# Second attention in rounds of two heads with projected q and k, and the high half of the 512-key slot from GpSimd

## The chip, the cores and the metric

The kernel runs on the 8 cores of one Trainium2 chip. Each core does the whole first layer for one of the two batch rows and then its own two query tiles (128 rows each) of the second layer; the cores exchange nothing. The metric is the device time in microseconds (us) of the slowest core. "The page" is the profile page of the slowest core (core 3) in one profiled execution. TensorE is PE, VectorE is DVE, ScalarE is ACT, GpSimd is POOL and SyncE, which issues the DMAs, is SP.

## The reference, cut to what matters

```python
x = _layernorm(x + _L0_attn_ref(...)); x = _layernorm(x + _L0_ffn_ref(...))
x = _layernorm(x + _L1_attn_ref(...)); x = _layernorm(x + _L1_ffn_ref(...))

# _L1_attn_ref: 16 heads of 64, causal, s = 1024, x is (2, 1024, 128)
QKV = inputs @ Wqkv_w.T + Wqkv_b
scores = jnp.einsum('bhqd,bhkd->bhqk', Q, K) / math.sqrt(HEAD_DIM) + mask
m = jnp.max(scores, axis=-1, keepdims=True)
z = jnp.exp(scores - m)
S = z / (jnp.sum(z, axis=-1, keepdims=True) + ghost.reshape(1, -1, 1, 1))
A = jnp.einsum('bhqk,bhkd->bhqd', S, V)
return A.transpose(0, 2, 1, 3).reshape(b, s, NHEAD * HEAD_DIM) @ Wo_w.T + Wo_b
```

The kernel keeps nearly float32 precision by splitting each operand into a high part, which PE takes in its faster float32 form, and a low part (the rest), and multiplying three times: low by high, high by low, high by high.

## The kernel before, in words

One list, `PLAN`, sets the order of all work. Every engine walks through the same list and issues only its own share of each step, so an engine's queue is in the order of the list and a waiting instruction holds back all behind it. An `item` is one bank of PSUM (512 float32 a partition) that PE fills (`filled`), ACT copies out as the high part (`hi_done`) and DVE subtracts for the low part (`lo_done`). A ring of banks belongs to each item, and PE waits for the DVE or ACT read of the bank's former user.

The stages are: the first attention (32 rounds, `first_heads`: each takes one pair of heads and two query tiles, a long and a short one), its output projection (`output(0, ...)`), LayerNorm and the quantised feed-forward, LayerNorm, the second attention (`second_heads`), its output, and the last feed-forward.

In the first attention two heads lie on the two halves of the partitions. The matmuls of their scores take 64 rows each and alternate between the halves (line 809, shape 64x512 in the profile).

The second attention before goes head by head. Ahead of it, in `output(0, 2)` and `output(0, 3)`, four items `a` multiply each head's Wq and Wk into one 128 by 128 matrix (`a_all`, line 699) and an item `yb` makes the key-side bias (line 703, `y_bias`). For each head the item `y` is then x times that matrix for the core's 256 query rows, and the scores are `y` against the transposed x itself (`xT_hi`, `xT_lo`), with all 128 partitions as contraction; no k is ever made. A core's two query tiles are two slots: m = 0 looks at 1024 keys (tile `big`), m = 1 at 512 (tile `small`). One head's steps are:

- PE: scores of 1024 (`s2 h 0`), `y` of the next head, the first third of the value products of head h-3, scores of 512, one item `v` (values of one key tile for eight heads), the other two thirds.
- DVE: mask and running minimum of the 1024 (`neg2`, line 1138), low part of `y` (line 1069), `cast2` (the float16 high part of the previous head's 512 exponentials, written as a TENSOR_REDUCE, line 1248), `neg2` of the 512, low part of `v` (line 1077), the division (`norm2h`, lines 1167 to 1169).
- ACT: exponentials of the 1024 twice, once to float16 (line 1006) and once to float32 (line 1007), `v`, exponentials of the 512 once.
- POOL: the float16 low part (line 625), float32 minus high part, for 1024 and for 512 keys.
- SP: a transposing DMA of both parts to `pT_two` (line 545) for the value products (lines 816 to 818).

The items `y`, `v` and `wo` of this stage share one bank, 7 (`SECOND_RING`), apart from the first few.

## Time and profile before

| | us |
|---|---|
| time before, median of 3 runs | 431.65 (429.83 to 434.67) |
| the profiled execution, its own time | 432.84 |
| its span, core 3 | 431.1 (cores: 423.7 to 431.1) |
| PE busy in the span | 336.5 (78%) |
| DVE busy | 297.6 (69%) |
| ACT busy | 284.7 (66%) |
| POOL busy | 223.6 (52%) |
| second attention, from its first transpose of x to its last division | 276.05 to 384.5 |

The shares are averages over stages with different limits. The second attention is a quarter of the span, and what matters in it is the order in which the four engines wait for each other. In the profile, PE's clock is given as a share of full speed (1.00 is 2.4 GHz, 0.50 is 1.2 GHz).

### The profile page before, as it was taken

Reading aid. Unit: us, or ns where it says so; the run is one execution under the profiler, and the core shown is the slowest. Engines: PE = TensorE matmul, PEld = TensorE weight load, DVE = VectorE, ACT = ScalarE, POOL = GpSimd, SP = SyncE. Lnnn points to the kernel's source line nnn. Section 1 sums busy time; section 2 is a strip of 40 time slices with the busy share of each in tenths; the row PEclk is TensorE's granted clock in tenths of the full one; section 3 lists DMA queues with packets and bytes.
Section 4 is the critical chain, followed back from the end, with each engine's and each line's share of the span. In section 5 each row is a group of like instructions: output and inputs, shape, how many; then the busy total and the mean of one; then the engine's idle time right before and its main releaser. Section 6 shows DMA issues by size and latency. Waiting matters only on the chain. (4 is left out here: it accounts for less than half of the span.)

```text
span 431.1 us, 10388 instructions; the slowest of 8 cores (423.7 to 431.1 us)
## 1 busy us (share of the span) xinstructions
PE 336.5 (78%) x3833; PEld 270.9 (63%) x3833; DVE 297.6 (69%) x786; ACT 284.7 (66%) x416; POOL 223.6 (52%) x187
## 2 busy tenths in 40 slices
PE   2776988889888799887779972277999999679583
PEld 1544666667666577666579861255776677468583
DVE  1477898888888879887735757835777777526532
ACT  2469899998989789997841325254777778516332
POOL 3008787897879878998940212004366667610000
PEclk9989899999999989998969995568899999858898
DMA  5324599998999999999999200263588978930000
GB/s 154 86 61 112 127 185 219 217 216 191 198 214 145 193 218 201 225 212 218 171 232 199 74 0 0 55 215 73 116 146 149 148 137 169 171 75 0 2 0 12
DMA packets 214385, 59.62 MB, mean 138 GB/s; under 512 B 203712, under 2 KB 212800, under 8 KB 214336
## 3 DMA queue, kind: packets, MB, share of 16 engines
q1 hardware_dynamic: 214336, 58.96, 73.7%
q8 instruction: 31, 0.51, 0.5%
q14 instruction: 18, 0.15, 0.2%
HBM read 8.48 MB, written 0.13 MB: 20 GB/s over the span
## 5 line engine op out<-in xcount | busy, mean ns | idle before, releaser
L612 POOL TENSOR_TENSOR hl_job<-p_job,hl_job 128x128 f16<-128x128 f32 (+7 forms) x128 | 160.3, 1288 | 35.8 <-DVE hl_job L1259 21.5
L997 ACT ACTIVATE p_job<-p_job,neg_max 128x128 f32<-128x128 f32 (+7 forms) x128 | 92.1, 763 | 0.8 <-DVE neg_max L1124 0.8
L625 POOL TENSOR_TENSOR hl_two<-probs,hl_two 128x1024 f16<-128x1024 f32 (+1 forms) x32 | 52.6, 1653 | 63.7 <-ACT probs L1007 30.8
L1124 DVE CUSTOM_DVE_ANT_0 p_job<-big,mask 128x1024 f32<-128x1024 f32 (+3 forms) x64 | 64.7, 1019 | 11.9 <-PE big L809 11.3
L816 PE MATMUL av<-v_all,pT_job 128*128 128x65 f16 x576 | 61.6, 196 | 11.5 <-DMA pT_job<-hl_job 11.4
L995 ACT ACTIVATE hl_job<-p_job,neg_max 128x1024 f16<-128x1024 f32 (+3 forms) x64 | 62.9, 983 | 10.4 <-DVE neg_max L1124 6.3
L816 PEld LDWEIGHTS av<-v_all,pT_job 128*128 128x128 f16 x576 | 53.8, 98 | 24.6 <-issue 22.6
L817 PE MATMUL av<-v_all,pT_job 128*128 128x64 f16 x576 | 61.3, 197 | 0.0
L818 PE MATMUL av<-v_all,pT_job 128*128 128x65 f16 x576 | 61.1, 195 | 0.0
L818 PEld LDWEIGHTS av<-v_all,pT_job 128*128 128x128 f16 x576 | 54.4, 101 | 0.0
L817 PEld LDWEIGHTS av<-v_all,pT_job 128*128 128x128 f16 x576 | 54.3, 99 | 0.2
L1077 DVE SCALAR_TENSOR_TENSOR v_all<-av,v_scale,v_all 128x512 f16<-128x512 f32 x24 | 17.6, 749 | 23.7 <-ACT v_all L911 22.8
L1007 ACT ACTIVATE probs<-probs,neg_max 128x1024 f32<-128x1024 f32 (+1 forms) x32 | 29.0, 922 | 0.0
L1124 DVE CUSTOM_DVE_ANT_0 p_job<-small,mask 128x128 f32<-128x128 f32 (+3 forms) x64 | 28.6, 484 | 0.4 <-PE small L809 0.3
L809 PE MATMUL small<-k_lo,q_hi 64*128 64x256 f32 (+2 forms) x64 | 13.7, 413 | 19.2 <-DVE k_lo L1039 6.5
L1259 DVE TENSOR_REDUCE hl_job<-p_job 128x128 f16<-128x128 f32 (+3 forms) x64 | 28.0, 479 | 0.5 <-ACT p_job L997 0.5
L816 PE MATMUL av<-v_all,pT_two 128*128 128x65 f16 x192 | 23.2, 203 | 6.4 <-DMA pT_two<-hl_two 4.3
L816 PEld LDWEIGHTS av<-v_all,pT_two 128*128 128x128 f16 x192 | 18.7, 102 | 12.2 <-issue 8.1
L1006 ACT ACTIVATE hl_two<-probs,neg_max 128x1024 f16<-128x1024 f32 x16 | 18.4, 1149 | 9.6 <-DVE neg_max L1138 5.4
L1138 DVE CUSTOM_DVE_ANT_0 probs<-big,slot_mask 128x1024 f32<-128x1024 f32 x16 | 19.5, 1219 | 7.0 <-PE big L653 7.0
L809 PE MATMUL big<-k_lo,q_hi 64*128 64x512 f32 (+2 forms) x128 | 22.5, 430 | 1.6 <-DVE q_lo L1039 1.6
L817 PE MATMUL av<-v_all,pT_two 128*128 128x64 f16 x192 | 23.0, 203 | 0.0
(321 smaller groups left out, 886.2 us busy)
## 6 DMA issues: line engine op xcount, KB each, us to landing
h_nat<-in_L_ffn_h_w SPq DMA_DIRECT2D x2, 1024.0 KB, 9.6
pT_job<-hl_job SPq DMA_TRANSPOSE x64, 5.3
w_qk<-in_L_attn_Wqkv_w SPq DMA_DIRECT2D x2, 512.0 KB, 8.5
w_nat<-in_L_ffn_w_w SPq DMA_DIRECT2D x3, 256.0 KB, 6.1
x_tok<-in_x SPq DMA_DIRECT2D x2, 256.0 KB, 4.4
w_qk<-in_L_attn_wq SPq DMA_DIRECT2D x8, 64.0 KB, 3.9
w_qk<-in_L_attn_wk SPq DMA_DIRECT2D x8, 64.0 KB, 4.4
w_vo<-in_L_attn_wv SPq DMA_DIRECT2D x1, 512.0 KB, 6.8
```

Source lines behind the costliest of these rows:

```text
L612: nc.gpsimd.tensor_tensor(hl_of(n, e)[:, WIDTH + columns.start:WIDTH + columns.stop], p_of(n, e)[:, columns], hl_of(n, e)[:, columns], ALU ...
L625: nc.gpsimd.tensor_tensor(part_of(h, m, 1), probs[:, h % 2, SLOT_KEYS[m]], part_of(h, m, 0), ALU.subtract).then_inc(pl_done, 1)
L809: last = mm((big, small)[size][e][:, lo:lo + cols], wq[side][r, m * P:(m + 1) * P], wk[side][r, lo:lo + cols], start=first, stop=final)
L816: mm(out, ph, v[:, 0:D + 1], start=start, stop=False)
L817: mm(out[:, 0:D], ph, v[:, D + 2:VW], start=False, stop=False)
L818: return mm(out, pl, v[:, 0:D + 1], start=False, stop=stop)
L995: nc.scalar.activation(hl_of(n, e)[:, columns], place, ACT.Exp, scale=-1.0, bias=bias).then_inc(hi_act, 1)
L997: nc.scalar.activation(place, place, ACT.Exp, scale=-1.0, bias=bias).then_inc(exp_done, 1)
L1007: nc.scalar.activation(place, place, ACT.Exp, scale=-1.0, bias=bias).then_inc(exp_done, 1)
L1124: nc.vector.tensor_tensor_reduce(out=p_of(n, e)[:, columns], in0=(big, small)[size][e][:, 0:keys], in1=mask[:, S - keys:S], scale=-SCALE, ...
L1138: nc.vector.tensor_tensor_reduce(out=probs[:, h % 2, SLOT_KEYS[m]], in0=(big, small)[m][h % 2][:, :], in1=masked, scale=-SCALE, scalar=-MA ...
L1259: nc.vector.tensor_reduce(hl_of(n, e)[:, columns], p_of(n, e)[:, columns].unsqueeze(2), AX.X, ALU.max).then_inc(hi_dve, 1)
```

## The change: what it does

The second attention now goes in 8 rounds of two heads, as the first one does. The joined matrices, `y` and the joined bias are gone. Round n makes the projections of pair n+1: `qkw2` (two transposes of weights), `k2` (keys of 1024 tokens for two heads, two items of 512 with the bias added on the way out) and `q2` (the 256 query rows). They use the banks of the short scores (`HEAD_RING`, 4 and 5); the items `v` use banks 6 and 7, in turn with the value products, which now have a bank per round instead of one. The scores are 64-row matmuls of two heads in turn. The value products of a pair follow two rounds later (`SECOND_LAG = 2`) instead of three heads later. `probs`, `hl_two` and `pT_two` have four slots. DVE's `cast2` is gone: GpSimd makes the high part of the 512-key slot by `tensor_copy`, right before its subtraction. Two loads of the bias in columns (`b_qk`) replace two of half their size (`bq_nat`), a GpSimd memset goes.

```diff
-SECOND_RING = [7]
-SECOND_WIDE = [7, 6]
...
+SECOND_LAG = 2
...
+def second_items(p, ring):
+    yield "item", "qkw2", (p,), "AD", ring
+    for half in range(2):
+        yield "item", "k2", (p, half), "AD", ring
+    yield "item", "q2", (p,), "AD", ring
...
 def second_heads():
-    y = lambda h: [("item", "y", (h,), "AD", SECOND_RING)] if h < H else []
-    score = lambda h, m: [("s2", h, m), ("neg2", h, m)]
-    values = lambda h, t: [("av2", h, t)] if h >= 0 else []
-    steps = [("item", "xT", (1, j), "AD", WIDE_RING) for j in range(2)] + [("item", "xsT", (0,), "AD", WIDE_RING)]
-    steps += [("item", "y", (0,), "AD", WIDE_RING), ("heads", 1)]
-    early, late = value_items(1, [0], SECOND_WIDE), value_items(1, [1], SECOND_RING)
-    for i in range(H + SECOND_LAG):
-        h = i - SECOND_LAG
-        fill = early[3 * i:3 * i + 3] if i < SECOND_LAG else late[h:h + 1]
-        if i < H:
-            steps += score(i, 0) + y(i + 1) + values(h, 0) + ([("cast2", i - 1)] if i else [])
-            steps += [("exp2", i, 0)] + values(h, 1) + score(i, 1) + fill + values(h, 2)
-            steps += [("exp2", i, 1)]
+    first = list(second_items(0, WIDE_RING))
+    steps = [("item", "xT", (1, j), "AD", WIDE_RING) for j in range(2)] + [first[1], ("item", "xsT", (0,), "AD", WIDE_RING)]
+    steps += first[2:] + [("heads", 1)]
+    early, late = value_items(1, [0], VALUE_RING), value_items(1, [1], VALUE_RING)
+    for n in range(PAIRS + SECOND_LAG):
+        m = n - SECOND_LAG
+        if n >= PAIRS:
+            if n == PAIRS:
+                steps.append(("hi2", n - 1))
+            steps += [("av2", m, 0), ("av2", m, 1), ("norm2h", m)]
+            continue
+        if n + 1 < PAIRS:
+            items = list(second_items(n + 1, HEAD_RING))
         else:
-            steps += ([("cast2", i - 1)] if i == H else []) + values(h, 0) + values(h, 1) + values(h, 2)
-        steps += [("norm2h", h)] if h >= 0 else []
-        if 8 <= h < 10:
-            steps.append(("item", "wo", (1, h - 8), "A", SECOND_RING))
+            items = [("item", "wo", (1, j), "A", HEAD_RING) for j in range(2)]
+        if n < SECOND_LAG:
+            turn = early[4 * n:4 * n + 4]
+        else:
+            turn = [s[:4] + (VALUE_RING[1 - m % 2:2 - m % 2],) for s in late[2 * m:2 * m + 2]]
+        half = len(turn) // 2
+        values = [[("av2", m, e)] if m >= 0 else [] for e in range(2)]
+        rests = [("rest",) + s[1:] for s in items]
+        steps += [("s2", n, BIG)] + items[0:2] + values[0]
+        steps += [("neg2", n, BIG, 0)] + rests[0:2] + [("neg2", n, BIG, 1), ("exp2", n, BIG, 0)] + items[2:4]
+        steps += [("hi2", n - 1)] if n else []
+        steps += rests[2:4] + [("now",) + s[1:] for s in turn[0:half]]
+        steps += [("s2", n, LITTLE), ("exp2", n, BIG, 1)] + values[1]
+        steps += [("neg2", n, LITTLE, e) for e in range(2)] + [("exp2", n, LITTLE, e) for e in range(2)]
+        steps += [("norm2h", m)] if m >= 0 else []
+        steps += [("now",) + s[1:] for s in turn[half:]]
...
     if part == 2:
-        steps += [("item", "wv", (1, j), "AD", OUT_RING) for j in range(2)] + joined_weights()[:2]
+        steps += [("item", "wv", (1, j), "AD", OUT_RING) for j in range(2)]
     if part == 3:
-        steps += joined_weights()[2:]
+        steps.append(("item", "qkw2", (0,), "AD", OUT_RING))
...
+                elif step[0] == "hi2":
+                    n = step[1]
+                    for size in (BIG, LITTLE):
+                        for e in range(2):
+                            sp.wait_ge(pl_done, count_of(n, size, e))
+                            if n >= 2:
+                                sp.wait_ge(av_done, FIRST_JOBS + 2 * (n - 2) + e + 1)
+                            sp.dma_start(pT_two[:, slot_of(n, e), TURNED[size], :], hl_two[:, slot_of(n, e), BOTH[size]],
+                                         transpose=True).then_inc(second_turned(n, size, e), 16)
...
-                elif step[0] in ("exp2", "cast2"):
-                    if step[0] == "exp2" and step[2] == 1:
-                        continue
-                    h, m = step[1], 0 if step[0] == "exp2" else 1
-                    pool.wait_ge(exp_done, FIRST_NEGS + 2 * h + m + 1)
-                    if m == 0:
-                        pool.wait_ge(ph_act, h + 1)
-                    else:
-                        pool.wait_ge(ph_dve, h + 1)
-                    nc.gpsimd.tensor_tensor(part_of(h, m, 1), probs[:, h % 2, SLOT_KEYS[m]], part_of(h, m, 0),
-                                            ALU.subtract).then_inc(pl_done, 1)
+                elif step[0] == "hi2":
+                    n = step[1]
+                    for size in (BIG, LITTLE):
+                        for e in range(2):
+                            pool.wait_ge(exp_done, second_count(n, size, e))
+                            if size == LITTLE:
+                                if n >= 2:
+                                    pool.wait_ge(second_turned(n, LITTLE, e), 16 * (n // 2))
+                                nc.gpsimd.tensor_copy(part_of(n, LITTLE, e, 0), probs_of(n, LITTLE, e)).then_inc(ph_pool, 1)
+                            pool.wait_ge(ph_act if size == BIG else ph_pool, 2 * n + e + 1)
+                            nc.gpsimd.tensor_tensor(part_of(n, size, e, 1), probs_of(n, size, e), part_of(n, size, e, 0),
+                                                    ALU.subtract).then_inc(pl_done, 1)
...
-                elif kind == "a":
+                elif kind == "qkw2":
                     pe.wait_ge(qk2_in, 32)
-                    for k, h in enumerate(joined_heads(w[0])):
-                        r = half_of(h)[0]
-                        last = mm(ps[:, P * k:P * k + P], w_qk2[r, 0, h // 2, :], w_qk2[r, 1, h // 2, :], start=True, stop=True)
-                elif kind == "yb":
-                    pe.wait_ge(column_w, 16 * 6)
-                    for k in range(PAIRS):
-                        last = mm(ps[:, 2 * k:2 * k + 2], w_qk2[:, 1, k, :], bq_nat[:, k, :], start=True, stop=True)
-                elif kind == "y":
-                    h = w[0]
-                    after("a", item_of_head(h))
+                    last = transposes(ps, [w_qk2[:, i, w[0], :] for i in range(2)])
+                elif kind == "k2":
+                    p, half = w
+                    after("qkw2", p)
+                    after("xT", 1, half)
+                    r = slice(half * BANK, (half + 1) * BANK)
+                    last = three(ps[:, :], qkT_hi[:, p % 2, P:2 * P], qkT_lo[:, p % 2, P:2 * P], xT_hi[:, r], xT_lo[:, r])
+                elif kind == "q2":
+                    p = w[0]
+                    after("qkw2", p)
                     after("xsT", 0)
-                    last = three(ps[:, 0:NQ], a_all[:, h, 0, :], a_all[:, h, 1, :], xsT_hi[:, :], xsT_lo[:, :])
+                    last = three(ps[:, 0:NQ], qkT_hi[:, p % 2, 0:P], qkT_lo[:, p % 2, 0:P], xsT_hi[:, :], xsT_lo[:, :])
...
+                side = n % 2
+                if size == BIG:
+                    after("k2", n, 1)
+                    after("q2", n)
+                for e in range(2):
+                    if n:
+                        pe.wait_ge(neg_done, second_count(n - 1, size, e))
+                    free(*((2 * e, 2 * e + 1) if size == BIG else (4 + e,)))
+                    if size == LITTLE:
+                        scored[e] = second_count(n, size, e)
+                q = slice(side * NQ + (1 - size) * P, side * NQ + (2 - size) * P)
+                keys = (2 - size) * BANK
+                for wq, wk, first, final in ((q_hi, k_lo, True, False), (q_lo, k_hi, False, False), (q_hi, k_hi, False, True)):
+                    for lo in range(0, keys, BANK):
+                        for e in range(2):
+                            r = slice(e * D, (e + 1) * D)
+                            last = mm((big, small)[size][e][:, lo:lo + BANK], wq[0][r, q], wk[side][r, lo:lo + BANK],
+                                      start=first, stop=final)
+                            if final and lo + BANK == keys:
+                                last.then_inc(mx_done, 1)
...
+                    evacuate(k_hi[p % 2][:, half * BANK:(half + 1) * BANK], ps, ACT.Identity, bias=b_qk[:, 1, p:p + 1])
+                elif kind == "q2":
+                    p = w[0]
+                    evacuate(q_hi[0][:, p % 2 * NQ:(p % 2 + 1) * NQ], ps[:, 0:NQ], ACT.Identity, bias=b_qk[:, 0, p:p + 1])
...
+                    stt(out=k_lo[p % 2][:, r], in0=ps, scalar=b_qk[:, 1, p:p + 1], in1=raw(k_hi[p % 2][:, r]),
+                        op0=ALU.add, op1=ALU.subtract).then_inc(lo_done, 1)
...
-                elif kind == "cast2":
-                    h = step[1]
-                    dve.wait_ge(exp_done, FIRST_NEGS + 2 * h + 2)
-                    if h >= 2:
-                        dve.wait_ge(turned_two[1][h % 2], 16 * (h // 2))
-                    nc.vector.tensor_reduce(part_of(h, 1, 0), probs[:, h % 2, SLOT_KEYS[1]].unsqueeze(2), AX.X,
-                                            ALU.max).then_inc(ph_dve, 1)
```

DVE in the second attention. Before, this is one head in the steady part (two neighbouring rounds of one head are alike; `y` is the next head's projection):

```order
L1138 ISA probs,neg_max<-big,slot_mask 128x1024
L1138 ISA neg_max 128x1
L1069 SCALAR_TENSOR_TENSOR y_lo<-av,y_bias,y_hi 128x256
L1248 TENSOR_REDUCE hl_two<-probs 128x512
L1138 ISA probs,neg_max<-small,slot_mask 128x512
L1138 ISA neg_max 128x1
L1077 SCALAR_TENSOR_TENSOR v_all<-av,v_scale,v_all 128x8x64
L1167 TENSOR_TENSOR l_sum<-av,ghost_bc 128x2
L1168 RECIPROCAL l_inv<-l_sum 128x2
L1169 TENSOR_TENSOR o_second<-av,l_inv 128x2x64
```

And this is the first part of one round of two heads after the change, up to its first `v` (`qkT_lo`, `k_lo` and `q_lo` are the low parts of the next pair's weights, keys and queries):

```order
L1161 ISA probs,neg_max<-big,slot_mask 128x1024
L1161 ISA neg_max 128x1
L1062 TENSOR_TENSOR qkT_lo<-small,qkT_hi 128x256
L1088 SCALAR_TENSOR_TENSOR k_lo<-small,b_qk,k_hi 128x512
L1161 ISA probs,neg_max<-big,slot_mask 128x1024
L1161 ISA neg_max 128x1
L1088 SCALAR_TENSOR_TENSOR k_lo<-small,b_qk,k_hi 128x512
L1093 SCALAR_TENSOR_TENSOR q_lo<-small,b_qk,q_hi 128x256
L1101 SCALAR_TENSOR_TENSOR v_all<-av,v_scale,v_all 128x8x64
```

The low part of the weights now stands behind the first head's mask and minimum, and both low parts of the keys lie around the second head's; nothing of `hl_two` is left on DVE.

ACT in the same round after the change (`hl_two` is the float16 exponential of a head's 1024 keys, `probs` the float32 one):

```order
L935 ACTIVATE qkT_hi<-small 128x256
L935 ACTIVATE k_hi<-small,b_qk 128x512
L1029 ACTIVATE hl_two<-probs,neg_max 128x1024
L1030 ACTIVATE probs<-probs,neg_max 128x1024
L935 ACTIVATE k_hi<-small,b_qk 128x512
L935 ACTIVATE q_hi<-small,b_qk 128x256
L935 ACTIVATE v_all<-av,v_scale 128x8x64
L1029 ACTIVATE hl_two<-probs,neg_max 128x1024
L1030 ACTIVATE probs<-probs,neg_max 128x1024
L1030 ACTIVATE probs<-probs,neg_max 128x512 x2
L935 ACTIVATE v_all<-av,v_scale 128x8x64
```

The second half of the keys and the queries are copied out only after the two long exponentials of the first head.

PE at the start of a round after the change, here round 1, in which no value products stand yet:

```order
L876 MATMUL big<-k_lo,q_hi 128x512 x4
L876 MATMUL big<-k_hi,q_lo 128x512 x4
L876 MATMUL big<-k_hi,q_hi 128x512 x4
L668 MATMUL small<-ident,w_qk 128x128 x2
L662 MATMUL small<-xT_lo,qkT_hi 128x512
L663 MATMUL small<-xT_hi,qkT_lo 128x512
L664 MATMUL small<-xT_hi,qkT_hi 128x512
```

The projection of the keys stands right behind the transposes of its weights, with nothing between them; in later rounds the value products of the first head stand behind it.

## Rows read from the trace of the kernel before

**Rows 1.** Windows: window, length, busy us and count of PE, PEld, DVE, ACT, POOL; PEclk, DMA, GB/s
```profile
285.00:295.00 10.00, 8.21 (x24) 6.30 (x23) 4.49 (x8) 6.39 (x8) 2.13 (x1) 0.67 0.52 166
335.00:345.00 10.00, 9.59 (x102) 6.77 (x101) 8.02 (x20) 6.93 (x9) 5.84 (x4) 1.00 0.97 155
```

**Rows 2.** Timeline: start us, us, engine, line, operation; first transpose, divisions of heads 0, 7, 15
```profile
276.05 1.94 PE L657 MATMUL small<-ident,x_tok 128*128 128x128 f32 x8 [8.87 <-ACT x_tok L978]
...
314.19 0.15 DVE L1167 TENSOR_TENSOR l_sum<-av,ghost_bc 128x2 f32<-128x2 f32 x1
...
351.89 0.15 DVE L1167 TENSOR_TENSOR l_sum<-av,ghost_bc 128x2 f32<-128x2 f32 x1
...
383.82 0.16 DVE L1167 TENSOR_TENSOR l_sum<-av,ghost_bc 128x2 f32<-128x2 f32 x1 [3.48 <-PE av L818]
```

**Rows 3.** Timeline of DVE and ACT, one head of the second attention
```profile
325.55 1.22 DVE L1138 CUSTOM_DVE_ANT_0 probs<-big,slot_mask 128x1024 f32<-128x1024 f32 x1
...
326.81 1.15 ACT L1006 ACTIVATE hl_two<-probs,neg_max 128x1024 f16<-128x1024 f32 x1 [0.58 <-DVE neg_max L1138]
...
328.90 0.67 ACT L911 ACTIVATE v_all<-av,v_scale 128x512 f16<-128x512 f32 x1
...
329.67 0.75 DVE L1077 SCALAR_TENSOR_TENSOR v_all<-av,v_scale,v_all 128x512 f16<-128x512 f32 x1 [1.31 <-ACT v_all L911]
```

**Rows 4.** Timeline of PE and DVE in the first attention, two rounds
```profile
121.65 0.51 PE L809 MATMUL small<-k_lo,q_hi 64*128 64x512 f32 x2 [0.85 <-DVE v_all L1077]
...
122.56 0.20 PE L816 MATMUL av<-v_all,pT_job 128*128 128x65 f16 x1
...
123.49 0.74 PE L809 MATMUL big<-k_lo,q_hi 64*128 64x512 f32 x4
...
129.80 0.50 PE L651 MATMUL small<-xT_lo,qkT_hi 128*128 128x512 f32 x1
...
130.37 0.39 PE L653 MATMUL small<-xT_hi,qkT_hi 128*128 128x512 f32 x1
...
125.19 1.22 DVE L1124 CUSTOM_DVE_ANT_0 p_job<-big,mask 128x1024 f32<-128x1024 f32 x1 [0.20 <-PE big L809]
...
126.34 0.42 DVE L1039 TENSOR_TENSOR qkT_lo<-small,qkT_hi 128x256 fp32r<-128x256 f32 x1
```

**Rows 5.** Timeline of PE, an item `v` and what follows it
```profile
321.84 0.50 PE L651 MATMUL av<-wvT_lo,xT_hi 128*128 128x512 f32 x1
...
322.88 0.20 PE L816 MATMUL av<-v_all,pT_two 128*128 128x65 f16 x1
```

**Rows 6.** Groups of POOL and ACT by form: count | busy us, mean ns | idle before
```profile
L625 POOL TENSOR_TENSOR hl_two<-probs,hl_two 128x1024 f16<-128x1024 f32 x16 | 34.3, 2141 | 30.8 <-ACT probs L1007 30.8
...
L625 POOL TENSOR_TENSOR hl_two<-probs,hl_two 128x512 f16<-128x512 f32 x16 | 18.6, 1165 | 32.9 <-DVE hl_two L1248 30.5 <-ACT hl_two L1006 2.4
...
L573 POOL CAST ident_bf<-ident 128x128 bf16<-128x128 f32 x1 | 0.3, 289 | 0.1
```

**Rows 7.** Timeline of the first output: items `a` on PE, next transposes, next BN_STATS
```profile
244.44 1.71 PE L699 MATMUL big<-w_qk 64*128 64x128 f32 x16
...
246.08 1.09 PE L657 MATMUL small<-ident,o_first 128*128 128x128 f32 x8
...
252.30 1.71 PE L699 MATMUL small<-w_qk 64*128 64x128 f32 x16
...
256.14 0.28 DVE L1176 BATCH_NORM_STATS2 bn<-z_tok 128x6 f32<-128x128 f32 x1
```

**Rows 8.** Timeline of PE in the first attention: two waits ahead of a slow stretch
```profile
145.76 0.19 PE L816 MATMUL av<-v_all,pT_job 128*128 128x65 f16 x1 [1.63 <-DMA pT_job<-hl_job]
...
149.78 0.19 PE L816 MATMUL av<-v_all,pT_job 128*128 128x65 f16 x1 [1.07 <-DMA pT_job<-hl_job]
```

**Rows 9.** Windows as in Rows 1, the start of the slow stretch
```profile
151.00:153.00 2.00, 1.65 (x31) 1.47 (x28) 1.71 (x8) 2.00 (x3) 1.16 (x2) 0.67 1.28 290
```

**Rows 10.** Timeline of ACT, last head: its wait for a transpose
```profile
373.30 1.15 ACT L1006 ACTIVATE hl_two<-probs,neg_max 128x1024 f16<-128x1024 f32 x1 [3.53 <-DMA pT_two<-hl_two]
```

More of the change, by code:

```diff
@@ L668, in item @@
                     pe.wait_ge(neg_done, scored[bank - 4])
+                if bank in (6, 7) and weighed[bank - 6]:
+                    pe.wait_ge(norm_done, weighed[bank - 6])
                 if kind == "xT":
@@ L841, in values @@
                 last.then_inc(av_done, 1)
-            def second_scores(h, m):
-                n, slot, side = FIRST_NEGS + 2 * h + m, SLOT_OF[m], h % 2
-                place = (big, small)[m][side]
-                if m == 0:
-                    after("y", h)
-                free(*((2 * side, 2 * side + 1) if m == 0 else (4 + side,)))
-                pe.wait_ge(neg_done, n - 3)
-                q = slice(slot * P, (slot + 1) * P)
-                for at in range(0, (slot + 1) * BANK, BANK):
-                    r = slice(at, at + BANK)
-                    last = three(place[:, r], y_hi[:, side, q], y_lo[:, side, q], xT_hi[:, r], xT_lo[:, r])
-                last.then_inc(mx_done, 1)
```

195 lines of the change are left out of this document (86 added, 109 removed).

## The prediction

> **What bounds the kernel now.** I read the page first: no engine is busy over 78% of the span, so a share decides nothing, and the change touches the second attention and the output ahead of it. I then cut the span into windows, and read one steady head of that stage in the timeline of each engine. In the steady part PE is busy 9.6 of 10 us at full clock, DVE 8.0 and ACT 6.9, while the first 10 us run at a clock of 0.67 [rows 1]. The stage starts at 276.05, the first head's division at 314.19, the eighth's at 351.89, the last one's at 383.82, and the three steps of a division end 0.7 later, at 384.5 [rows 2]. So it takes 108.5 us: 38.1 to fill, 37.7 for seven heads (5.39 a head, 10.8 for two), 31.9 for the last eight, which have no `v`, and 0.7.
>
> The 5.39 us are a ring of two engines: DVE's minimum starts at 325.55, ACT's exponentials at 326.81, ACT's copy of `v` at 328.90, DVE's low part of `v` at 329.67, and the division and the next minimum follow at once [rows 3]. PE has about 0.35 us of slack in it. The second attention is thus bound by the order of DVE and ACT, with PE close behind.
>
> **The change, part by part.** *The output of the first attention.* Two blocks of `a` go. The first holds PE from 244.44 to 246.08, with the next transposes right behind it: 1.6 us, all on the path, since PE's next products wait for those transposes. The second starts at 252.30; behind it come its copies, `yb` and its copy, and only then DVE's statistics at 256.14 [rows 7]. In its place stand two transposes, a copy and a subtraction of 256 columns: about 0.45 + 0.4 + 0.4 us (a 256-column subtraction is 0.42 [rows 4]), then 0.15 for the small copy of `wq`. The statistics start near 253.8: 2.3 us. Together **-3.9 us** before the stage starts.
>
> *The steady round.* I lay one round out by what each engine must wait for, in the order the lists give. In the first attention, which has these scores, the start of the long scores to the first minimum is 125.19 - 123.49 = 1.70, and the next DVE instruction follows 1.15 later [rows 4]. From there:
>
> - DVE's minimum of head 0: 1.15; low part of the next weights 0.42 [rows 4], for which PE waits with the keys' projection right behind its transposes.
> - PE's first keys: 130.37 + 0.39 - 129.80 = 0.96 [rows 4]; handovers 0.1.
> - ACT copies them: 0.6 (its `v` copy of that size takes 0.67, with 0.1 overlapped), then head 0's two exponentials, 328.90 - 326.81 = 2.09 [rows 3], then the second keys, 0.6. Only then can DVE make the low parts of keys and queries: 0.7 + 0.42, handover 0.1.
> - PE's short scores use the banks of the keys and queries, so they wait for that: handover 0.05, then 122.56 - 121.65 = 0.91 [rows 4]; value products of one head, 36 small matmuls at the pace of the 27 in 122.56 to 123.49 [rows 4] without their changeover, 1.15; one `v`, 322.88 - 321.84 = 1.04 [rows 5]; then the next long scores.
>
> The sum is 1.70 + 1.15 + 0.42 + 0.96 + 0.10 + 0.60 + 2.09 + 0.60 + 1.22 + 0.05 + 0.91 + 1.15 + 1.04 = **12.0 us a round**, against 10.8. No engine is full in it: PE has 8.6 us of work (scores 1.6 + 0.9, projections 0.3 + 1.5 + 0.6, two `v` 2.1, values 2.2, less overlaps), ACT 8.5, DVE 7.7, POOL 8.0. PE now stands idle twice, 1.5 us each: before the keys, and before the short scores. What DVE loses, its two casts of 0.6, lay beside nothing that PE waited for in this layout, and gives nothing.
>
> On PE the 64-row scores cost 1.60 us for two heads (12 matmuls), against 12 full ones of 0.235 before: PE's load falls by 1.2 us a round there, and the keys' projection takes it back. The Trainium skill (TensorEngine Tiling (Array Packing), Theoretical Speedup and Key Properties) gives 64-row tiles up to twice the rate, and says that changing the tiling mode drains the engine. By the first alone a round would be 0.2 us shorter; the rows above include the changeovers, and I keep them.
>
> *GpSimd's copy.* Before, the trace has no copy of 512 float32 to float16 on POOL. A cast of 128 columns takes 0.289, the subtraction of 512 takes 1.165 [rows 6]; four casts of 128 would be 1.16. I take 0.7, between them; the ends are 0.29 and 1.17. POOL then has 2 x 2.14 + 2 x 1.165 + 2 x 0.7 = 8.0 us a round [rows 6], under 12.0, and nobody waits for it in the steady part, because the values follow two rounds later. It counts only at the end, twice: 1.4 us, 0.6 to 2.3.
>
> *The whole stage.* Start to first long scores: 8.6 us at half clock (four transposes of x each, two keys, queries, each waiting for its low part). Round 0 has no values and two more `v`: 12.0 - 1.15 + 2.1 + 0.6 (ACT's second copy) = 13.5, and PE's part of it, near 6 us, runs at a clock of 0.67 [rows 1], so +2.9: 16.4. Round 1: 12.9. Rounds 2 to 5: 48.0. Round 6, without `v`: 11.0. The end from the last long scores: 5.6 until ACT has made the first pair of exponentials, POOL 8.0, the last transpose 3.3, the last values and division 1.2: 18.1. Sum 115.0, against 108.5: **+6.5**.
>
> *Two additions.* The stage before has stalls on transposes at its end (ACT waits 3.53 us for one [rows 10]) that are in its 108.5. The new end issues four transposes of one pair in 8 us; I add 1.0 for such waits (0 to 3.5). The clock: in the first attention two PE waits of 1.63 and 1.07 us [rows 8] lie ahead of a stretch at half speed, 0.67 over 151 to 153 [rows 9]. The new round has two waits of 1.5 us in 12 us, a little sparser. I add 1.4 us for one or two such stretches in the stage (0 to 9, see the rivals).
>
> *Costed at nothing.* The larger bias loads (SP's queue, at the start; the next use of that queue on the path is much later than they end), the four slots, and the transposes in the steady rounds: the same bytes a head, in 12.0 us instead of 10.8, and two rounds of time to land. If the lag were shorter, POOL's 8.0 us and a transpose of 3 to 6 us would come onto the path.
>
> Sum: -3.9 + 6.5 + 1.0 + 1.4 = **+5.0 us**. The profiled execution took 432.84 us (span 431.1), so 437.8; the median of the runs is 1.2 lower, so **436.7**. A measurement of this kernel tells 1% from no change: 427.3 and 436.0 are the bounds.
>
> **The rivals.**
>
> 1. *Forecast, 0.50:* the ring as laid out, 434 to 440.
> 2. *PE's clock falls in every round, 0.13.* For it: rows 8 and 9. Against: the steady stage before, and most of the first attention with waits of up to 1 us, stay at 1.00. A stretch of 3.5 us at half speed in each of seven rounds adds about 1.3 us where PE is on the ring: +9 in place of 1.4, so 444.
> 3. *The ring holds but its ends are cheaper, 0.24:* no waits for transposes, no slow stretch, round 0 at full clock (-2.9): -5.3 from the forecast's sum, 431.4.
> 4. *The other side, 0.13: the rounds run at the engines' load.* The decisive place is DVE's low part of the weights: if it does not stand on the ring, because ACT and DVE work on other heads while PE waits, the round is ACT's 8.5 us divided by the 0.82 to 0.85 to which ACT is filled in the first attention by the page: 10.2. Six rounds of 1.8 less: -11, so 426. It decides from about 10.5 us a round on. Against it: in the first attention the weights' transposes and the keys that use them stand in different rounds, here in the same one.
> 5. *The copy isn't cheap* is part of the range: at 1.17 it adds 0.9.
>
> **How the numbers follow.** The likeliest case gives 436.7. Left out below 428 is most of case 4, above 444 half of case 2, so about 2 in 10 with the edges; the likeliest case's own range is 434 to 440. Faster by over 1% is case 4 less its upper part: 0.12. Within 1%: case 3 and the lower quarter of case 1, 0.36. Slower: 0.52.
>
> **What would show it.** In the changed kernel: the minima of the first head of neighbouring rounds 12.0 us apart (under 10.8 refutes the ring); PE idle about 1.5 us before the first keys, released by DVE's low part of the weights, and about as much before the short scores, released by the queries' low part; the statistics 3.9 us earlier; POOL's CAST at 0.3 to 1.2 us; POOL never waited for except in the last round; PE's clock at 1.00 in the steady rounds. The forecast is wrong if the two PE waits are shorter than 0.7 us, or if the clock reads 0.5 in each round.

## The result and the profile after

The changed kernel takes **457.54 us** (median of 4 runs, 456.17 to 460.78), against 433.16 for the kernel before in the same series: ratio 1.056, interval 1.046 to 1.066. The forecast was 436.7, with a range of 428 to 444. The direction was right, the size was not: 24 us slower instead of 5, and outside the range. The profiled execution took 456.59 us on core 0, against the 432.84 of before. In some executions, of e8, e11 and e13 above all, one die was disturbed and ran at a lower clock: the times below are medians over all executions, the ratios leave the disturbed ones out, and where too few were left I give single executions without a ratio.

The page of the changed kernel: its span, busy time by engine, and of the chain of waits the shares by engine and the first steps.

```profile
span 454.5 us, 10399 instructions; the slowest of 8 cores (448.5 to 454.5 us)
PE 329.1 (72%) x3825; PEld 260.5 (57%) x3825; DVE 294.6 (65%) x757; ACT 291.3 (64%) x428; POOL 232.8 (51%) x202
PE 33%; DMA 19%; DVE 17%; ACT 14%; issue 9%; POOL 7%; DVEq 0%; SPq 0%; POOLq 0%; ACTq 0%
DMA pT_job<-hl_job 15%; POOL hl_job L621 6%; PE big L823 4%; DVE p_job L1148 3%; PE big L876 3%; PE big L668 2%; PE small L662 2%; PE av L830 2%; ACT hl_job L1018 2%; ACT probs L1030 2%; ACT hl_two L1029 2%; PE big L753 2%; PE small L753 2%
```

No engine gained work worth 24 us (PE has 7 us less, ACT 7 and POOL 9 more). The largest step of the chain is the transposing DMA `pT_job<-hl_job`, 15% of the span. It belongs to the *first* attention, of which the change edits nothing. The timeline of the changed kernel, first transposes of x and last division of the second attention:

```profile
287.97 1.30 PE L668 MATMUL big<-ident,x_tok 128*128 128x128 f32 x5 [8.74 <-ACT x_tok L1001]
...
408.27 0.42 DVE L1191 TENSOR_TENSOR o_second<-av,l_inv 128x256 f32<-128x256 f32 x1
```

So the stage starts at 288.0 on core 0 where it started at 276.05 on core 3 [rows 2], and takes 120.7 us where it took 108.5. One core says little here, because the start varies by 6 us from core to core. Over the eight cores the mean start moves from 272.9 to 286.6 (**+13.7**) and the mean stage from 107.2 to 119.0 (**+11.8**). The start was forecast 3.9 us *earlier*, the stage, with its two additions, 8.9 longer. The first is the miss; the second has the right sign and is 2.9 us off.

The mean time of the first attention's last value product parts the 13.7: it moves from 234.6 to 251.9, **17.3 us** later. From there to the start of the stage, the stretch in which the blocks `a` stood, it is 38.3 us before and 34.7 after, which is 3.6 shorter.

Where the 17.3 us come from shows in the group of those DMAs. The rows are count, shortest/median/longest in ns, first and last start; then who waited for them (us, times), and the time to landing. Before:

```profile
L522 SPq DMA_TRANSPOSE pT_job<-hl_job x64: 1936/2381/4327, 37.1 to 226.1; - x64
  PE av L816: 11.4, 8
  ACT hl_job L995: 3.6, 4
DMA to landing us min/median/max: 4.0/5.3/7.7
```

After the change:

```profile
L534 SPq DMA_TRANSPOSE pT_job<-hl_job x64: 2422/2930/4171, 38.9 to 242.8; - x64
  PE av L830: 27.6, 30
  ACT hl_job L1018: 11.8, 12
DMA to landing us min/median/max: 4.6/5.5/7.6
```

The same 64 transposes of the same bytes (18 blocks of 128 by 128 each) take 2.93 us instead of 2.38 at the median, and the shortest 2.42 instead of 1.94. PE waits for them 27.6 us instead of 11.4. The median landing (5.5 against 5.3) hardly tells it; the duration and the wait do.

What the change did to them is move them. It replaces `bq_nat` and `y_bias` (64 bytes a partition each) by `b_qk` (64 bytes), so every tensor allocated behind lies 64 bytes lower. `hl_job`, the source, starts at byte 85,504 of a partition before (1152 bytes below the first tensor, then the sum of the allocations), a multiple of 256, and at 85,440 after.

The second attention itself, one steady round of the changed kernel, 341.25 to 353.53. DVE (a number in brackets is the idle time before the row, and what ended it):

```profile
341.25 1.23 DVE L1161 CUSTOM_DVE_ANT_0 probs<-big,slot_mask 128x1024 f32<-128x1024 f32 x1
...
342.40 0.42 DVE L1062 TENSOR_TENSOR qkT_lo<-small,qkT_hi 128x256 fp32r<-128x256 f32 x1
344.79 0.75 DVE L1088 SCALAR_TENSOR_TENSOR k_lo<-small,b_qk,k_hi 128x512 fp32r<-128x512 f32 x1 [1.98 <-ACT k_hi L935]
345.46 1.21 DVE L1161 CUSTOM_DVE_ANT_0 probs<-big,slot_mask 128x1024 f32<-128x1024 f32 x1
...
347.44 0.75 DVE L1088 SCALAR_TENSOR_TENSOR k_lo<-small,b_qk,k_hi 128x512 fp32r<-128x512 f32 x1 [0.76 <-ACT k_hi L935]
348.11 0.47 DVE L1093 SCALAR_TENSOR_TENSOR q_lo<-small,b_qk,q_hi 128x256 fp32r<-128x256 f32 x1
...
353.53 1.23 DVE L1161 CUSTOM_DVE_ANT_0 probs<-big,slot_mask 128x1024 f32<-128x1024 f32 x1
```

PE in the same round:

```profile
341.14 0.44 PE L668 MATMUL small<-ident,w_qk 128*128 128x128 f32 x2
343.03 0.47 PE L662 MATMUL small<-xT_lo,qkT_hi 128*128 128x512 f32 x1 [1.45 <-DVE qkT_lo L1062]
...
348.73 0.50 PE L876 MATMUL small<-k_lo,q_hi 64*128 64x512 f32 x2 [1.57 <-DVE q_lo L1093]
```

Windows as in [rows 1], of that round and of its second PE wait (the clock is the number after POOL's):

```profile
341.00:353.00 12.00, 8.98 (x109) 6.60 (x109) 7.73 (x18) 8.77 (x12) 7.81 (x7) 1.00 0.76 125
...
347.00:349.00 2.00, 0.43 (x3) 0.30 (x4) 1.55 (x3) 2.00 (x4) 1.98 (x1) 1.00 0.03 7
349.00:351.00 2.00, 2.00 (x43) 1.62 (x41) 1.54 (x6) 1.92 (x3) 0.57 (x1) 1.00 1.04 73
```

GpSimd's copy in the changed kernel, and what POOL waited for from 275 to 400:

```profile
L634 POOL CAST hl_two<-probs x16: 606/611/620, 313.5 to 400.6; 128x512 f16<-128x512 f32 x16
...
POOL hl_two L636 <- ACT probs L1030: 65.1, 15, 32.8
```

The round is 12.28 us against the 12.0 laid out, with both PE waits where they were forecast (before the keys, before the short scores) and of the forecast length. The two rounds behind this one (353.53, 365.83, 378.11) take 12.30 and 12.28, all three at full clock; the one ahead took 13.01 at 0.87, behind a PE wait of 2.25 us. The copy takes 0.611 us. From 341.25 to 378.11 no wait of PE, DVE or ACT is put down to POOL; only SP's queue, which issues the transposes, waits for it.

### The profile page after: what moved, and what is told of

Read it like the earlier page. It is cut to its first block, busy times and chain, and to the rows that moved or that the text cites. A ratio compares the mean times of both kernels' runs of the same rounds, so it can differ in the third digit from the quotient of the medians.

```text
span 454.5 us, 10399 instructions; the slowest of 8 cores (448.5 to 454.5 us)
## 1 busy us (share of the span) xinstructions
PE 329.1 (72%) x3825; PEld 260.5 (57%) x3825; DVE 294.6 (65%) x757; ACT 291.3 (64%) x428; POOL 232.8 (51%) x202
## 4 chain that ended last, share of the span: by engine, by line
PE 33%; DMA 19%; DVE 17%; ACT 14%; issue 9%; POOL 7%; DVEq 0%; SPq 0%; POOLq 0%; ACTq 0%
DMA pT_job<-hl_job 15%; POOL hl_job L621 6%; PE big L823 4%; DVE p_job L1148 3%; PE big L876 3%; PE big L668 2%; PE small L662 2%; PE av L830 2%; ACT hl_job L1018 2%; ACT probs L1030 2%; ACT hl_two L1029 2%; PE big L753 2%; PE small L753 2%; PE av L831 2%; ACT p_job L1020 2%
## 5 line engine op out<-in xcount | busy, mean ns | idle before, releaser
L830 PE MATMUL av<-v_all,pT_job 128*128 128x65 f16 x576 | 61.8, 196 | 27.8 <-DMA pT_job<-hl_job 27.6
L1018 ACT ACTIVATE hl_job<-p_job,neg_max 128x1024 f16<-128x1024 f32 (+3 forms) x64 | 63.0, 984 | 17.9 <-DMA pT_job<-hl_job 11.8
L662 PE MATMUL small<-xT_lo,qkT_hi 128*128 128x512 f32 x44 | 20.9, 474 | 12.5 <-DVE qkT_lo L1062 11.1
L830 PE MATMUL av<-v_all,pT_two 128*128 128x65 f16 x192 | 22.0, 203 | 6.6 <-DMA pT_two<-hl_two 6.6
L1088 DVE SCALAR_TENSOR_TENSOR k_lo<-small,b_qk,k_hi 128x512 fp32r<-128x512 f32 x15 | 11.3, 751 | 22.1 <-ACT k_hi L935 22.1
L823 PE MATMUL small<-k_lo,q_hi 64*128 64x256 f32 (+2 forms) x64 | 13.7, 415 | 14.0 <-DVE k_lo L1062 4.8
```

What stands on the lines that cost most here:

```text
L662: mm(dst, w_hi, m_lo, start=start, stop=False)
L823: last = mm((big, small)[size][e][:, lo:lo + cols], wq[side][r, m * P:(m + 1) * P], wk[side][r, lo:lo + cols], start=first, stop=final)
L830: mm(out, ph, v[:, 0:D + 1], start=start, stop=False)
L1018: nc.scalar.activation(hl_of(n, e)[:, columns], place, ACT.Exp, scale=-1.0, bias=bias).then_inc(hi_act, 1)
```

## The experiments

The theory after the two traces was A: the time ahead of the stage is lost by the addresses of the transposes' tensors, their source above all, and the rest is the ring of the forecast. Its rivals were B: something of the change itself (its casts on POOL, its loads, its larger tensors) slows the first attention; and C: the addresses of the destination or of other tensors do it. "Offset" below is the distance of `hl_job` from its place in the kernel before.

### The address: eight kernels

**e1_after_pad**, the changed kernel with the 64 bytes given back:

```diff
+        sb("pad", [P, 16])
         shares = sb("shares", [P, P], F32R)
```

> The changed kernel with 64 bytes of unused space a partition ahead of the tensor shares, so that everything allocated behind it (the float16 rows and the transposed rows of both attentions among it) lies again where it lay in the kernel before. Theory A (addresses): the changed kernel gave up 64 bytes a partition, and the transposing DMAs are slower from or to the new addresses; then the median transpose of the first attention takes 2.4 us on its queue instead of 2.93, the wait of PE for them falls from 27.6 to near 11 us, and the time falls by 14 to 17 us from the changed kernel's 457.5 to about 442, 1.01 to 1.03 times the kernel before. Theory B (loads): the larger bias load, or something else in the early part, disturbs the DMA queue; then nothing changes, 457 us, ratio 1.056.

443.73 us, ratio 1.019 (1.004 to 1.034). The profiled execution took 437.93, beside the 437.8 that the forecast had for it; the other one that the ratio rests on took 443.94, so the agreement is better than the measurement can carry.

```profile
L535 SPq DMA_TRANSPOSE pT_job<-hl_job x64: 1917/2380/4672, 38.2 to 224.6; - x64
  PE av L831: 10.9, 10
```

The transposes are as short as before. The first attention's last value product comes at 234.8 in the mean (234.6 before), the stage starts at 269.0, 3.9 us earlier than before, and takes 117.8 us.

**e2_before_shift**, the kernel before with the same pad:

> The kernel before with the same 64 bytes of unused space, so that what lies behind it moves by 64 bytes; no instruction changes. Theory A: transposes slow from a median of 2.38 to about 2.9 us on the queue and the time rises by 14 to 20 us, to about 447 to 453, ratio 1.03 to 1.05. Theory B: no change, ratio 1.00.

450.83 us, ratio 1.041 (1.031 to 1.050). The kernel before loses 18 us by an unused tensor of 64 bytes, and e1 has all that B names and ends its first attention when the kernel before does, so B is not needed.

**e5_shift_dst** and **e6_shift_src** part source and destination. e5 has only the second of these two pads, e6 both; both lengthen `rows_end` so that what lies behind moves by 128 bytes:

```diff
+        sb("pad0", [P, 16], F32, rows)    # e6 only, ahead of hl_job
         hl_job = sb("hl_job", [P, 6, 2 * WIDTH], F16, rows)
+        sb("pad1", [P, 16], F32, rows)    # e5 and e6, ahead of pT_job
         pT_job = sb("pT_job", [P, 6, 18, P], F16, rows)
```

> The kernel before with only pT_job, the destination of the first attention's transposes, moved by 64 bytes a partition; its source hl_job stays, and what lies behind moves by 128. Theory A1 (the destination's address counts): the median transpose takes near 2.9 us on the queue instead of 2.4, the first attention gets 14 to 17 us longer, total near 447 to 450, ratio 1.035 to 1.04. Theory A2 (the source's address counts): no change in the first attention, ratio 1.00. If the two share it: between.

> The kernel before with only hl_job, the source of the first attention's transposes, moved by 64 bytes a partition; pT_job and what lies behind move by 128. Theory A1 (destination): ratio 1.00, which also shows that a move as such costs nothing. Theory A2 (source): median transpose near 2.9 us, ratio 1.035 to 1.04.

The destination is free (432.64 us, ratio 1.0005, 0.996 to 1.006), the source isn't (451.73 us, ratio 1.049, 1.035 to 1.063). With both pads the destination of e6 lies 128 bytes higher, which e5 did not try; in e2 it lies 64 higher, where e5 shows it to be free, and the loss is there too. The groups of the DMA, of e5:

```profile
L523 SPq DMA_TRANSPOSE pT_job<-hl_job x64: 1835/2419/4242, 36.9 to 224.7; - x64
  PE av L817: 10.2, 9
```

of e6:

```profile
L524 SPq DMA_TRANSPOSE pT_job<-hl_job x64: 2501/2901/4437, 37.4 to 245.3; - x64
  PE av L818: 27.2, 23
```

**e10_shift_src32**, as e6 with an offset of 32 bytes:

> The kernel before with the source of the first attention's transposing DMAs (hl_job) 32 bytes higher, their destination and all behind it 128 bytes higher. If what counts is that the source starts at a multiple of 128 bytes, it is as slow as at 64: transposes near 2.9 us, PE waits for them some 27 us, ratio 1.04 to 1.05. If an odd 32 bytes is worse still (more pieces split), the transposes are over 3.3 us and the ratio over 1.08. If only the distance of 64 bytes matters, they stay at 2.4 us and 1.00.

452.15 us, ratio 1.045 (1.041 to 1.049), the transposes 2.97.

**e13_after_src**, and **e16_after_src_again** for its ratio: the changed kernel with both pads of e6, which puts `hl_job` alone back at its byte.

> The changed kernel with nothing but the source of the first attention's transposes (hl_job) 64 bytes higher, at the byte it has in the kernel before, and what lies behind it (pT_job and the later tensors) 128 bytes higher; the second attention's hl_two and all ahead of hl_job stay where the change put them. If hl_job's address alone is the loss, transposes of 2.4 us, ratio as with the pad over all, 1.019 (1.00 to 1.03). If other tensors that moved by 64 bytes carry a part (hl_two, operands of the engines), the ratio stays above 1.035.

> The kernel of e13_after_src once more, for a ratio, since disturbed executions left it without one. By its undisturbed execution, 437.98 us beside the 437.93 of the kernel with the pad over all: ratio 1.019 (1.00 to 1.03). Were another tensor's address to count, 1.035 or more.

e13 gave one execution, 437.98 us; e16 took 443.76, ratio 1.023 (1.015 to 1.031). The transposes of e16:

```profile
L536 SPq DMA_TRANSPOSE pT_job<-hl_job x64: 1917/2388/4393, 37.5 to 224.2; - x64
  PE av L832: 9.9, 11
```

`hl_job`'s address alone brings back what the pad over all brought back. What is left between 1.023 and e1's 1.019 is within their intervals. The mean stage of e16 is 119.9 us against 117.8. In e16 `hl_two`, the source in the second attention, still lies 64 bytes below a multiple of 256, and its transposes take 1.88 instead of 1.50 us; 1.3 of the 2.1 us come behind the last round's first minimum, where PE waits for just these transposes (in e1 1.68, 1.66 and 1.42 us on core 3). That they are the cause was not tried by itself.

**e14_before_shift128** and **e15_before_shift256**, the kernel before with a pad of `[P, 32]` and of `[P, 64]` over all:

> The kernel before with everything 128 bytes higher, so that the transposes' sources lie at a multiple of 256 bytes; in all kernels so far with transposes of 2.4 us they lay at 128 beyond one, by the sum of the allocations. If a multiple of 128 is what is wanted, the transposes stay at 2.4 us and the ratio at 1.00 (0.995 to 1.005). If 256 is wanted and half of it is a middle state, they are shorter, 2.0 to 2.2 us, and the ratio 0.98 to 0.99. If only that one address is fast, 2.9 us and 1.045.

> The kernel before with everything 256 bytes higher. The program's first tensor starts at byte 1152 of a partition, so by real addresses hl_job lies at 85504, a multiple of 256 and of 512, in all kernels whose transposes take 2.4 us; at 64 below, 32, 64 and 128 above it they take 2.9. If a multiple of 256 is what is wanted (the 256-byte rows of the source then start on such a boundary), transposes of 2.4 us and a ratio of 1.00 (0.995 to 1.005). If 512 is wanted, 2.9 us and 1.045.

e14 refutes the rule of a multiple of 128: 450.4 us, ratio 1.050 (1.037 to 1.063). e15: 430.54 us, ratio 0.996 (0.993 to 1.000). Their groups, e14:

```profile
L523 SPq DMA_TRANSPOSE pT_job<-hl_job x64: 2483/2948/4254, 37.2 to 244.0; - x64
  PE av L817: 21.3, 18
```

and e15:

```profile
L523 SPq DMA_TRANSPOSE pT_job<-hl_job x64: 1913/2458/4643, 37.5 to 225.1; - x64
  PE av L817: 10.9, 11
```

So in these kernels the transposes are fast when the source starts at a multiple of 256 bytes. The "multiple of 128" in some of the expectations came from a sum of the allocations that left out the 1152 bytes below the first tensor; so did e14's words that its source lies at a multiple of 256 (it lies 128 beyond one).

| offset of the source | kernel | median ns | ratio |
|---|---|---|---|
| 0, and +256 | before, e5, e1, e16; e15 | 2381, 2419, 2380, 2388; 2458 | 1.00 for the kernel before |
| -64 | after | 2930 | 1.056 with the change |
| +32, +64, +128 | e10; e2, e6; e14 | 2968; 2923, 2901; 2948 | 1.045; 1.041, 1.049; 1.050 |

Over all runs with the source on such a byte the median is 2.35 to 2.49 us, over all others 2.85 to 2.97. The cost does not grow with the offset. A transposed block takes 128 float16, 256 bytes, from each partition. The Trainium skill (DMA: Bandwidth & Descriptors, How a descriptor splits into AXI transactions) says that a read off a 256-byte boundary begins with a transaction from the boundary below, whose unused bytes cost beats as well. An estimate from that page, if each row of 256 bytes is a descriptor of its own: two transactions off the boundary, of 9 beats in all at +32 and 12 at +128, against one of 8. The traces agree on the boundary, and not on the beats: 2.97 us at +32 and 2.95 at +128. That the split is why they are slower is not shown.

### The casts: e3 and e4

**e3_before_copy**, the kernel before with `cast2` replaced by GpSimd's `tensor_copy`:

> The kernel before with one part of the change alone: the high part of the 512-key slot is a GpSimd copy ahead of its subtraction, DVE's reduce is gone; heads one by one, joined matrices and addresses as before. By the ring of DVE and ACT (the cast of 0.6 us lies in DVE's wait for ACT's copy of v, not on the ring) the steady head stays at 5.39 us; at the end of the stage 0.6 us of copy goes onto the path and 0.7 us of DVE's cast leaves it, and POOL no longer waits for DVE: 0 to -2 us, ratio 0.995 to 1.00. A rival: DVE's cast is on the ring, then 0.5 us a head comes off, 8 to 9 us less, ratio 0.98.

431.9 us, ratio 1.000 (0.996 to 1.004): same, as expected.

**e4_after_pad_dvecast**, e1 with the casts back on DVE, on the step at which POOL makes them:

```diff
-                                nc.gpsimd.tensor_copy(part_of(n, LITTLE, e, 0), probs_of(n, LITTLE, e)).then_inc(ph_pool, 1)
...
+                elif kind == "hi2":
+                    for e in range(2):
+                        nc.vector.tensor_reduce(part_of(n, LITTLE, e, 0), probs_of(n, LITTLE, e).unsqueeze(2), AX.X,
+                                                ALU.max).then_inc(ph_pool, 1)
```

> The changed kernel with the 64 bytes, and with the high part of the 512-key slot made again by VectorE (two reduces of 0.6 us a round, between the second head's minimum and the low part of the second keys). By the laid-out round VectorE waits 0.76 us for ScalarE just there, so a round of 12.3 us grows by 0 to 0.6 us: 0 to 4 us over the kernel with the 64 bytes alone. Rival: the reduces stand in no wait of VectorE, 1.2 us a round, 8 to 9 us more.

446.06 us, ratio 1.030 (1.019 to 1.041). The stage is 126.5 us in the mean against 117.8. Timeline of core 3, of DVE in one round and of PE in the next:

```profile
323.29 1.27 DVE L1269 TENSOR_REDUCE hl_two<-probs 128x512 f16<-128x512 f32 x2
324.49 0.74 DVE L1084 SCALAR_TENSOR_TENSOR k_lo<-small,b_qk,k_hi 128x512 fp32r<-128x512 f32 x1
...
338.42 0.50 PE L872 MATMUL small<-k_lo,q_hi 64*128 64x512 f32 x2 [1.92 <-DVE q_lo L1089]
```

and its windows around that wait:

```profile
337.00:339.00 2.00, 0.58 (x5) 0.54 (x6) 1.93 (x4) 2.00 (x4) 2.00 (x2) 0.99 0.00 0
339.00:341.00 2.00, 2.00 (x31) 1.45 (x28) 1.31 (x4) 1.37 (x3) 2.00 (x2) 0.50 1.46 126
341.00:343.00 2.00, 2.00 (x18) 1.52 (x15) 0.77 (x3) 0.67 (x2) 2.00 (x2) 0.66 1.00 216
```

The casts, 1.27 us, fill the 0.76 us in which DVE waits for the second keys, and push the low part of the keys 0.36 us later. This lengthens PE's wait before the short scores from 1.57 to 1.92 us, and the round from 12.28 to 12.65. Behind that wait PE's clock reads 0.50, that is 1.2 GHz, and such a round takes 14.1 us (minima at 330.59 and 344.73). Over the eight cores 18 of the 24 rounds 3 to 5 (counted from 0) are so; the other 6 have the same wait, kept a clock of 1.00 and took 12.6 us, so the wait alone does not decide it. In e1 and in the changed kernel all 24 of each took 12.3 us at 1.00. In the mean of the cores the rounds 2 to 6 are 1.0, 1.1, 1.7, 1.6 and 1.2 us longer than in e1, 6.6 of the stage's 8.7. Of the 4.4 in rounds 3 to 5 three times 0.36 are the casts themselves, and the other 3.3 come with the clock.

### The round: e7, e8, e9, e12, e11

**e7_ahead**, e1 with the next pair's weights transposed a round earlier, so that DVE's low part of them no longer stands between their transposes and the keys:

```diff
-    steps += first[2:] + [("heads", 1)]
+    steps += first[2:] + list(second_items(1, WIDE_RING))[0:1] + [("heads", 1)]
...
-            items = list(second_items(n + 1, HEAD_RING))
+            items = list(second_items(n + 1, HEAD_RING))[1:] + list(second_items(n + 2, HEAD_RING))[0:1] * (n + 2 < PAIRS)
```

The other items of a round move up by one place with it: both halves of the keys now stand ahead of the first head's exponentials.

> The changed kernel with the 64 bytes, and with the item qkw2 (transposed weights of a pair) made one round earlier, at the end of the list of items, so that the first keys no longer wait for the low part of their weights behind the first minimum. Theory (the ring as laid out: minimum, low part of the weights, keys, ScalarE's copies and exponentials, low parts, short scores, values, v): that takes the first minimum and the weights' low part off the ring, the round falls from 12.3 to about 10.5 us and the time by 10 to 13 us against the kernel with the 64 bytes, to about 430, ratio 0.985 to 1.00. Rival (the round is set by an engine's load or by the transposes): the round stays above 11.8 us, and the time at 440 or more.

425.08 us, ratio 0.984 (0.972 to 0.996), the steady round 10.54 us: as expected, with PE's wait before the keys gone and one of 1.19 us left. On core 3 the first head's minima start at 312.84, 323.38 and 333.92, and this is PE's wait before the short scores of the first of these rounds:

```profile
318.57 0.50 PE L877 MATMUL small<-k_lo,q_hi 64*128 64x512 f32 x2 [1.19 <-DVE qkT_lo L1063]
```

**e8_ahead_order**, again as **e9_ahead_order_again**: e7 with two moves, first the values of the second head ahead of the short scores, second the last `v` ahead of the short exponentials.

```diff
-        steps += [("s2", n, LITTLE), ("exp2", n, BIG, 1)] + values[1]
-        steps += [("neg2", n, LITTLE, e) for e in range(2)] + [("exp2", n, LITTLE, e) for e in range(2)]
-        steps += [("norm2h", m)] if m >= 0 else []
-        steps += [("now",) + s[1:] for s in turn[half:]]
+        steps += values[1] + [("s2", n, LITTLE), ("exp2", n, BIG, 1)]
+        steps += [("neg2", n, LITTLE, e) for e in range(2)] + [("now",) + s[1:] for s in turn[half:]]
+        steps += [("exp2", n, LITTLE, e) for e in range(2)] + ([("norm2h", m)] if m >= 0 else [])
```

> As the kernel before this one, and in addition the value products of the second head stand ahead of the short scores on TensorE, and the last v ahead of the short exponentials on ScalarE, so that TensorE has work while the low parts of keys and queries are made. By the laid-out round TensorE is then busy without a wait, 9.3 us a round, and the stage is 17 to 18 us shorter than with the 64 bytes alone: about 422 to 426, ratio 0.975 to 0.985, faster than the kernel before. Rival: GpSimd (7.8 us a round) and the transposes (48 blocks of 128 a round, near 4.1 us for 24 in the kernel before) bind first, and the round stays at 10 us or more: 428 or more.

> The same kernel as in e8_ahead_order, because that run came out disturbed on one die and gave no ratio. If the ring of e8's cores (9.47 us a round, stage 96.3 to 97.3 us against 103 to 106 in e7) holds, 8 us less than e7's 422.5 to 425: 415 to 418, ratio to the kernel before 0.965 (0.955 to 0.975). If the time is bound elsewhere, at the output behind the stage, it stays near e7's 0.984.

e8 gave one execution, 416.32 us, and no ratio. e9: 419.16 us over 7 runs, ratio **0.965** (0.961 to 0.970). Round 9.46 us, stage 97.1 us in the mean. Windows of two of its rounds:

```profile
312.00:331.00 19.00, 18.85 (x220) 13.81 (x220) 15.88 (x36) 17.42 (x25) 15.59 (x13) 1.00 1.08 177
```

PE is busy 18.85 of 19.00 us there: its own work is now the bound. (The end of a matmul is modelled in the profile, so this says that PE no longer waits, not that it runs at its peak.)

**e12_ahead_values**, the first move alone:

> e7 (weights a round ahead) with only the first of the two moves of e9: the value products of the second head ahead of the short scores. If the wait of PE before the short scores is what it takes away, the round falls from 10.54 to about 9.9 us and the ratio to 0.972 to 0.98; if the second move (the last v ahead of the short exponentials) carries the gain, it stays at 10.4 to 10.6 us a round and 0.984.

422.42 us, ratio 0.973 (0.968 to 0.978), and the round 9.48 us, here between the first head's minima of two rounds on core 4:

```profile
312.24 1.21 DVE L1162 CUSTOM_DVE_ANT_0 probs<-big,slot_mask 128x1024 f32<-128x1024 f32 x1
...
321.73 1.22 DVE L1162 CUSTOM_DVE_ANT_0 probs<-big,slot_mask 128x1024 f32<-128x1024 f32 x1
```

The first move carries the whole gain of the round; e9's ratio is a little lower, but its stage is only 0.5 us shorter, so I don't lay that on the second move.

**e11_ahead_order_unpadded**, e9 without its pad:

> The kernel of e9 without its pad of 64 bytes, so that the source of the transposes lies at 64 beyond a multiple of 128 as in the changed kernel. If the address costs what it cost in the other two pairs (14 to 20 us, all in the first attention), it is 430 to 437, ratio 0.995 to 1.01: the improved order would be lost again. If in this version the cost is hidden, under 425.

Two executions took 436.98 and 439.92 us, at and above the upper end of the 430 to 437 expected; there is no ratio. The stage starts at 288.0 in the mean instead of 267.5: the address costs 20 us here, and with it the best order of these runs is slower than the kernel before (431.46 in the same series).

## Why the prediction was wrong, by its steps

**Costed at nothing: the failed step.** There the prediction has the larger bias loads and the four slots at nothing, and its sum has no term for the first attention, which it took for untouched. The new tensors cost by where they put the others: 64 bytes less ahead of `hl_job`. e1 against the profile after gives the size, 17.6 us at the start of the stage (269.0 and 286.6) and 18.7 in the profiled executions; the ratios, 1.056 and 1.019, make it 16. Nothing in the trace of before speaks of it, but the diff does: it changes the sum of the allocations ahead of the source of 64 transposes.

**-3.9 ahead of the stage.** Right. From the first attention's last value product to the start of the stage it is 38.3 us before, 34.2 in e1, 34.4 in e16 and 34.7 in the changed kernel: 3.6 to 4.1 less. In the changed kernel the address buries it.

**The round, 12.0.** Measured 12.28, in e1 as well. Waits of 1.45 and 1.57 for the 1.5 each. The places are the forecast ones: e7 takes away the first and gains 1.75 us a round, e12 the second and gains 1.06.

**The stage, +6.5, and the additions of 1.0 and 1.4.** 117.4 laid out; in the mean 117.8 in e1 and 119.0 after. The forecast added to core 3's 108.5, and the mean before is 107.2, so as a difference it is +8.9 against +10.6 and +11.8. Within the 117.8 terms cancel: round 0 took 15.1 instead of 16.4, the stretch up to its first minimum 11.2 instead of 10.3, and the rounds at full clock 12.3 instead of 12.0. So the closeness of the sum is in part luck. The falls of the clock in rounds 1, 2 and 6 come to 1.3 us, for the 1.4. The end hides nothing: DVE's last division waits 7.92 us for the last values, which stand behind POOL and the last transposes.

**The copy, 0.7.** 0.611 us.

**"Gives nothing" of the casts taken from DVE.** Wrong in the new ring, right in the old (e3). The changed kernel leaves DVE 0.76 us idle ahead of the second keys; two casts of 0.6 are 1.2, so 0.4 a round had to come out, and 0.36 did. With it came the fall of the clock, 8.7 us of stage in all. The forecast's sum did not suffer, since it laid the round out without the casts.

**Rivals.** The clock (2) does not fall in every round of the changed kernel. Behind round 0 it falls in round 1 on three cores of eight, in round 2 on seven, behind the wait of 2.25 us, and in round 6 on two, behind one of 2.51 that all eight have; in e4, with the second wait 0.35 us longer, it falls in most rounds. The ends (3) are not cheaper: round 0 took 15.1 us and not 13.5, and PE waits for the last transposes. The engines' load (4) is what e7, e12 and e9 reach, through the place it named, but not this kernel. Its 0.82 to 0.85 was not ACT's fill: over 45 to 225 of the trace before ACT is busy 0.87 of the time and PE 0.84, which makes the rival's round 9.8 us instead of 10.2. A rival of the kind "a part that isn't edited changes" was missing, and it is the one that happened.

## What to carry to other kernels

A change in the size of any tensor moves all behind it: keep the source of every such transposing DMA (float16, within SBUF) at a multiple of 256 bytes, with a pad if need be, and compare the durations of DMAs that the change does not touch before explaining the rest. An instruction taken from an engine is worth its length less the idle time it lay in, and this is read in the new ring, not in the old. Where PE waits in every round for one low part, two things removed the wait here: making its input a round earlier (e7), and putting work that is ready ahead of the instruction that waits (e12).

## What was not expected of the hardware

An offset of 32, 64 or 128 bytes of the source costs a 128-row transpose of 18 blocks about 0.5 us (2.38 to 2.9 us median), the same for all three, and the destination nothing at 64. Rounds of 12.3 us with PE waits of 1.45 and 1.57 us ran at a clock of 1.00 in 24 of 24 cases (rounds 3 to 5 of eight cores); with 1.92 for the second the clock fell to 0.50 in 18 of 24, and behind a single wait of 2.51 us in round 6 in 2 of 8. So the length of one wait does not foretell it. Over 285 to 295 the clock was 0.67 before [rows 1] and 0.50 after on core 0, and round 0 behind it ran at 0.89 there and took 15.2 us.
